# Cached keys' 32x32 blocks by way of HBM in place of sixteen copies inside SBUF

## The diff under test

The sixteen copies of each step from `kv_raw` to `key_blocks` are replaced by one store of the gathered keys (128 rows x 4 x 128 values, 256 KB) to an internal HBM tensor and four loads of 64 KB from it, each of which fills 32 partitions of the block buffer in runs of 32 values (128 bytes). There are two HBM slots and two block buffers in SBUF: the old one and the first half of `down`, free once the LoRA is done. A load waits for the turn of the step two before it, not of the last step. The gather waits for the store of two steps before it in place of the copies.

```diff
--- before.py
+++ after.py
@@ -35,6 +35,7 @@
 HALF = NK // 2
 ADAPTERS, RANK = 8, 16
 RUNS = PSIZE // KT
+BLOCK = 32
 STEPS = HK * NB
 QW = REP * P
 KVW = 2 * P
@@ -125,7 +126,6 @@
         positions = sb("positions", [P, NB])
         chosen = sb("chosen", [P, NB])
         lora_bt = sb("lora_bt", [P, CH, P])
-        key_blocks = lora_bt[:].rearrange("p c n -> p (c n)")
         lora_at = sb("lora_at", [P, HID])
         down = sb("down", [P, TOK])
         xt_hi = sb("xt_hi", [P, CH, TOK], F32R)
@@ -144,8 +144,10 @@
         from_run = sb("from_run", [P, KT - 1])
         head_row = sb("head_row", [P, 1])
         rows_now = sb("rows_now", [P, 2], I32)
+        key_rows = nc.dram_tensor("key_rows", (2, P, KT * P), F32, kind="Internal").ap()
         kv_raw = sb("kv_raw", [P, 2, KT + 1, KVW])
         key_turned = lora_at
+        key_blocks = [lora_bt[:].rearrange("p c n -> p (c n)"), down[:, 0:L]]
         kt_hi = sb("kt_hi", [P, NK], F32R)
         kt_lo = sb("kt_lo", [P, NK], F32R)
         v_hi = sb("v_hi", [P, 2, KT + 1, P], F32R)
@@ -223,8 +225,8 @@
         kq_lo, p_lo, o_lo, acc_done = sem("kq_lo"), sem("p_lo"), sem("o_lo"), sem("acc_done")
         masked, bias_ready, inv_ready = sem("masked"), sem("bias_ready"), sem("inv_ready")
 
-        blocks_moved, blocks_turned, keys_hi, keys_lo = (
-            sem("blocks_moved"), sem("blocks_turned"), sem("keys_hi"), sem("keys_lo"))
+        keys_stored, keys_loaded = sem("keys_stored"), [sem("keys_loaded0"), sem("keys_loaded1")]
+        blocks_turned, keys_hi, keys_lo = sem("blocks_turned"), sem("keys_hi"), sem("keys_lo")
         v_hi_ready = sem("v_hi_ready")
         v_split, k_summed, k_ready, q_ready, p_scaled = (
             sem("v_split"), sem("k_summed"), sem("k_ready"), sem("q_ready"), sem("p_scaled"))
@@ -281,19 +283,31 @@
             sp.dma_start(xt[:, :, half:TOK], x_t[:, :, half:TOK]).then_inc(x_loaded[2], 16)
             sp.dma_start(w_in[:, :, 0:QW], w_first[:, :, 0:QW]).then_inc(w_loaded, 16)
 
-            def move_blocks(s):
+            def store_keys(s):
 
                 sp.wait_ge(gathered[s.slot], gather_count(s))
+                if (s - 2).real:
+                    sp.wait_ge(keys_loaded[s.slot], 64 * (s.at // 2))
+                sp.dma_start(key_rows[s.slot].rearrange("p (q n) -> p q n", q=KT),
+                             kv_raw[:, s.slot, 0:KT, 0:P]).then_inc(keys_stored, 16)
+
+            def load_keys(s):
+
                 if s.at == 0:
                     sp.wait_ge(down_done, 2)
+                elif s.at == 1:
+                    sp.wait_ge(up_done, 2 * CH)
                 else:
-                    sp.wait_ge(blocks_turned, s.count(1, 0))
-                for j in range(P // 32):
-                    for a in range(P // 32):
-                        sp.dma_start(key_blocks[32 * j:32 * j + 32, :].rearrange("p (q a c) -> p q a c", q=KT, a=P // 32)[:, :, a, :],
-                                     kv_raw[32 * a:32 * a + 32, s.slot, 0:KT, 32 * j:32 * j + 32]).then_inc(blocks_moved, 16)
-
-            move_blocks(Step(0))
+                    sp.wait_ge(blocks_turned, (s - 2).count(1, 1))
+                sp.wait_ge(keys_stored, s.count(16, 16))
+                rows = key_rows[s.slot].rearrange("(a x) (q n) -> x q a n", x=BLOCK, q=KT)
+                for j in range(P // BLOCK):
+                    part = slice(j * BLOCK, (j + 1) * BLOCK)
+                    sp.dma_start(key_blocks[s.slot][part, :].rearrange("x (q a c) -> x q a c", q=KT, c=BLOCK),
+                                 rows[:, :, :, part]).then_inc(keys_loaded[s.slot], 16)
+
+            store_keys(Step(0))
+            load_keys(Step(0))
 
             def body(i):
                 fetched = i + 3
@@ -301,7 +315,8 @@
                     wait_weights(sp, 0, IN_PIECES)
                     sp.dma_start(w_raw[:, 0:REP * HID], w_o[0]).then_inc(w_loaded, 16)
                 if fetched.real:
-                    move_blocks(fetched)
+                    store_keys(fetched)
+                    load_keys(fetched)
                 if i.real and i.batch == 1 and i.group + 1 < HK:
                     wait_weights(sp, i.group, PIECES)
                     sp.dma_start(w_raw[:], w_qkv[i.group + 1]).then_inc(w_loaded, 16)
@@ -690,10 +705,10 @@
 
             def turn_blocks(s):
 
-                dve.wait_ge(blocks_moved, s.count(256, 256))
+                dve.wait_ge(keys_loaded[s.slot], 64 * (s.at // 2 + 1))
                 if s.at:
                     dve.wait_ge(keys_lo, s.count(1, 0))
-                nc.vector.transpose(key_turned[:], key_blocks).then_inc(blocks_turned, 1)
+                nc.vector.transpose(key_turned[:], key_blocks[s.slot]).then_inc(blocks_turned, 1)
 
             def lo_new_key(s):
                 dve.wait_ge(kq_hi, s.count(2, 1))
@@ -919,7 +934,7 @@
         def _(pool):
             def gather(s):
 
-                pool.wait_ge(blocks_moved, (s - 2).count(256, 256))
+                pool.wait_ge(keys_stored, (s - 2).count(16, 16))
                 pool.wait_ge(v_split, (s - 2).count(1, 1))
                 if s.batch == 0:
                     pool.wait_ge(head_row_ready, s.at // NB)
```

## The program it belongs to

```python
x = x + einsum('bnr,bor->bno', einsum('bni,bri->bnr', x, B[ids]), A[ids])
q, k, v = x @ Wq.T, x @ Wk.T, x @ Wv.T                  # split into heads
q, k = rope(rmsnorm(q, q_norm_w), pos), rope(rmsnorm(k, k_norm_w), pos)
kc = k_cache[block_table].reshape(bsz, 512, 8, 128)     # vc from v_cache the same
k_all, v_all = concat([kc, k]), concat([vc, v])
scores = einsum('bqhd,bkhd->bhqk', q, k_all) * SCALE    # keys past cache_seqlens masked
x = x + einsum('bhqk,bkhd->bqhd', softmax(scores), v_all) @ Wo.T
```

## Where the time went without the edit

| | before |
|---|---|
| median of 3 runs | 1196.74 us (1196.16 to 1200.01) |
| the profiled execution's own time | 1197.25 us |
| its span | 1195.4 us |
| mean granted TensorE clock | 0.987 of full speed |
| busy: TensorE matmul | 1116.4 us (93%) |
| busy: VectorE | 924.3 us (77%) |
| busy: ScalarE | 756.0 us (63%) |
| busy: GpSimd | 724.0 us (61%) |
| DMA traffic | 163089 packets, 77.96 MB, of which 149280 packets under 512 bytes |
| HBM read, written | 57.67 MB, 2.10 MB |

### Its profile

How to read it: one execution, slowest core, us unless ns; L and a number is a source line. 1 busy time by engine, 2 the same in 40 slices (tenths; PEclk the granted TensorE clock), 3 DMA queues, 4 the chain that set the end, 5 groups by cost and what they waited for, 6 DMA issues and landing times.

```text
span 1195.4 us, 21138 instructions
## 1 busy us (share of the span) xinstructions
PE 1116.4 (93%) x6464; PEld 969.5 (81%) x6464; DVE 924.3 (77%) x2680; ACT 756.0 (63%) x2144; POOL 724.0 (61%) x829
## 2 busy tenths in 40 slices
PE   5779999999999999999999999999999999999997
PEld 2568887888888888888888888888888888888886
DVE  8777788778868778787877778787787877878774
ACT  3365576666656567666757657666676756766663
POOL 7564665665755666565665657565565646756651
PEclk9899999999999999999999999999999999999999
DMA  5213212232122321331221321323123231132120
GB/s 199 66 34 101 51 36 84 50 89 51 48 72 51 103 46 39 85 101 39 50 84 37 102 50 36 86 50 104 36 50 85 43 96 48 36 86 50 37 70 27
DMA packets 163089, 77.96 MB, mean 65 GB/s; under 512 B 149280, under 2 KB 149920, under 8 KB 161056
## 3 DMA queue, kind: packets, MB, share of 16 engines
q1 hardware_dynamic: 153760, 43.05, 15.6%
q0 software_dynamic: 9216, 33.56, 8.8%
HBM read 57.67 MB, written 2.10 MB: 50 GB/s over the span
## 4 chain that ended last, share of the span: by engine, by line
PE 18%; SPq 13%; DMA 10%; issue 3%; POOL 3%; DVE 3%; ACT 1%; POOLq 0%; ACTq 0%
SPq L293 13%; DMA kv_raw<-kv,rows_now 7%; DMA lora_bt<-kv_raw 3%; PE proj_ps L324 3%; PE score_ps L390 3%; PE proj_ps L326 3%; PE proj_ps L325 3%; PE turn_ps L404 2%; PE o_ps L324 2%; PE o_ps L326 2%; PE o_ps L325 1%; POOL v_lo L945 1%; DVE pt_lo L711 1%; POOL v_hi L943 1%; ACT probs L549 1%
## 5 line engine op out<-in xcount | busy, mean ns | idle before, releaser
L972 POOL TENSOR_SCALAR probs<-probs,row_inv 128x640 f32<-128x640 f32 x256 | 207.2, 811 | 299.4 <-DVE row_inv L733 299.2
L549 ACT ACTIVATE probs<-probs,row_bias,inv_rms 128x640 f32<-128x640 f32 x256 | 234.9, 918 | 138.0 <-DVE row_bias L728 137.6
L544 ACT ACTIVATE pt_hi<-turn_ps 128x512 fp32r<-128x512 f32 x320 | 188.4, 590 | 157.1 <-PE turn_ps L404 157.1
L711 DVE TENSOR_TENSOR pt_lo<-turn_ps,pt_hi 128x512 fp32r<-128x512 f32 x320 | 213.0, 679 | 24.7 <-ACT pt_hi L544 22.4
L721 DVE CUSTOM_DVE_ANT_0 probs<-score_ps,mask 128x640 f32<-128x640 f32 x256 | 208.7, 815 | 8.0 <-PE score_ps L390 1.1
L324 PE MATMUL proj_ps<-wqkv_hi,xt_hi 128*128 128x256 f32 (+1 forms) x512 | 181.7, 355 | 7.1 <-DVE xt_lo L825 7.1
L404 PE MATMUL turn_ps<-const,probs 128*128 128x128 f32 x1280 | 182.7, 274 | 1.4 <-POOL probs L972 1.2
L324 PE MATMUL o_ps<-pt_hi,v_hi 128*128 128x512 f32 x320 | 135.6, 424 | 49.6 <-DVE pt_lo L711 49.2
L326 PE MATMUL proj_ps<-wqkv_hi,xt_lo 128*128 128x256 f32 (+1 forms) x512 | 175.2, 342 | 0.0
L325 PE MATMUL proj_ps<-wqkv_lo,xt_hi 128*128 128x256 f32 (+1 forms) x512 | 174.3, 340 | 0.0
L404 PEld LDWEIGHTS turn_ps<-const,probs 128*128 128x128 f32 x1280 | 154.0, 141 | 20.4 <-POOL probs L972 1.4
(11 more groups left out here) (107 smaller groups left out, 2382.9 us busy)
## 6 DMA issues: line engine op xcount, KB each, us to landing
lora_bt<-kv_raw SPq DMA_DIRECT2D x1024, 16.0 KB
w_raw<-w_qkv SPq DMA_DIRECT2D x7, 1536.0 KB, 6.8
w_raw<-w_o SPq DMA_DIRECT2D x8, 1024.0 KB, 5.1
out<-acc SPq DMA_DIRECT2D x8, 256.0 KB, 2.2
probs<-x_t SPq DMA_DIRECT2D x2, 512.0 KB, 4.9
probs<-x_t SPq DMA_DIRECT2D x1, 1024.0 KB, 10.6
w_raw<-w_qkv SPq DMA_DIRECT2D x1, 1024.0 KB, 13.7
kv_raw<-kv,rows_now POOLq DMA_INDIRECT x64, 4.5
```

The costliest lines, as they stand in the source:

```text
L544: nc.scalar.activation(pt_hi[:, (s.at + k) % 2, :], turn_ps[:, k % 2, :], ACT.Copy).then_inc(p_hi, 1)
L549: nc.scalar.activation(row, row, ACT.Exp, bias=row_bias[:, s.slot, h:h + 1], scale=inv_rms[:, s.slot, h:h + 1], accum_out=row_sum[:, s.slo ...
L711: nc.vector.tensor_tensor(pt_lo[:, slot, :], turn_ps[:, k % 2, :], pt_hi[:, slot, :].bitcast(F32), ALU.subtract).then_inc(p_lo, 1)
L972: nc.gpsimd.tensor_scalar(row, row, row_inv[:, s.slot, h:h + 1], 1.0, ALU.mult, ALU.mult).then_inc(p_scaled, 1)
```

## Timing with the edit

New time over old: 0.9533, so faster.

| | before | after |
|---|---|---|
| median | 1197.64 us (1196.16 to 1200.01, 4 runs) | 1141.74 us (1141.72 to 1142.64, 4 runs) |
| ratio after/before | | 0.9533, 95% interval 0.9516 to 0.9551 |
| span of the profiled execution | 1195.4 us | 1140.0 us |
| mean granted TensorE clock | 0.987 | 0.991 |
| TensorE busy, and the rest of the span | 1116.4, 79.0 us | 1104.2, 35.8 us |

The account below looks back on a forecast made before the run. The prediction took TensorE to bound the kernel first and a transfer chain second. Of some 42 us of TensorE idle time it took about 36 us: 1197 - 36 = 1161 us, range 1145 to 1192.

Parts of the forecast that it names:

- The chain of transfers: SyncE's queue, gather to key blocks: one store and four loads cut 16.4 us to 12.3 to 15.3 us.
- Which wait goes: VectorE's 59.6 us for key blocks and TensorE's 49.2 us for `pt_lo` are one delay; most of it should go.
- The second buffer and the gather's own wait: Key-block fetch: loads can start before the previous turn, and the gather no longer waits for the copies; no separate size.
- The headroom: TensorE in the steady stretch: about 20 us idle per 520, some 42 us over 64 steps, is the next limit.
- The discount: Steps where VectorE also splits weights stay late, so about 36 us of the 42 us reaches the end.
- The rival, slower: 128-byte HBM reads cost some 100 ns each, making the chain 20.7 us or more: about 1240 us; chance of slower 0.10.

## Afterwards

### Why the prediction was right in direction and too small

The prediction took 36 us off, to 1161 us, and said 1145 us at the lowest; 55.9 us came off, to 1141.7 us. The main cause of the measured outcome is the number of transfers that SyncE's queue issues for one step. An issue took 0.60 us for 16 KB (0.64 us from one to the next) and 0.63 us for 64 KB, so sixteen of them made the time from the gather's issue to the key blocks 16.4 us, where the pipeline asks for the blocks 15.3 us after it (13.3 us in one step of each head). With half of the sixteen copies left out and nothing else changed (it leaves out half of the key blocks) the kernel took 1141.76 us, the same as the changed kernel's 1141.74 us; with sixteen loads of 16 KB in place of four of 64 KB on the new way over HBM it took 1365.29 us.

- **The chain of transfers, right in what shortens it, a little too long.** The prediction said that gather, sixteen issues and landing, 16.4 us, would become 12.3 to 15.3 us. It is 11.4 us in the step looked at: 4.26 us to the store, 2.66 us to the first load, three issues of 0.65 us, and 2.5 us from the last issue to its landing (11.7 us at the median of the steps). The lower end counted a fourth issue, though the landing already runs from the start of the last one, and a gather of 4.86 us, where the median landing is 4.4 us. The upper end was an allowance for slow reads of 128 bytes from HBM, and that price did not show, nor the 100 ns of its slower case, for which it had no row: a packet of the queue takes 0.208 x 16 x 1140.0 us / 175264 = 21.6 ns on average, where it was 19.4 ns. The mean includes the store and the weights, so it gives no price for one kind of packet; what bounds it is the landing, 2.5 us for a load of 512 blocks and 2.1 us for one of 128 in the kernel with sixteen loads.
- **Which wait goes, right.** The prediction took VectorE's 59.6 us for the blocks and TensorE's 49.2 us for `pt_lo` as one delay handed on. After the change VectorE's is gone and TensorE's is 5.8 us.
- **The second buffer and the gather's own wait, wrong as helpers.** The prediction counted on loads that can start before the last turn. Two buffers with the sixteen copies measured 1.0006 of the kernel before, and the new way with one buffer 1142.38 us. The last turn is over 2.1 us or more before the gather lands. The gather's earlier release has no run of its own, but with eight copies that wait is still in place and the gain is whole; and in the kernel before, the gather's preparation was put down to the copies in 20 steps for 3.4 us together, 0.17 us each, as much as it waits where GpSimd's own split releases it.
- **The headroom, mis-sized: this is the step that failed.** The prediction read TensorE's idle time, 20 us in 520, as all that could be won, 42 us over the steps. Measured, 55.5 us came out of them, 13.5 us more: with the 6 us of the next point that is the whole error of 19 us. Idle is not all that a stall costs. Over the whole execution TensorE's idle time fell by 43.2 us (79.0 to 35.8), close to those 42 us, but its busy time fell by 12.2 us as well (1116.4 to 1104.2) with the same 6464 matmuls. Of these, 5 us at most are clock: between 60 us and the end the kernel before has four stretches of 10 us at a granted clock of 0.83 and the kernel after one, and each costs up to 0.17 x 10 = 1.7 us. In one of them TensorE was idle for 1.5 us of 3, and the 7 us after that ran at 0.80 and 0.73. The other 7 us or more I put down to the tails of matmuls: alone, one is busy for about 0.4 us, in a row they start 0.23 us apart, so a tail that is not overlapped counts as busy at each stall. That share is argued, not shown. The work done shows it: in 500 us from 600 the kernel before has 2829 matmuls, the kernel after 2980. The gain in such a stretch is 500 x (1 - 2829/2980) = 25 us, where idle time shows 21. That takes the trace of after; but a better reading was in the trace of the kernel before alone, in the period of a step that no late turn delays, here from one value split to the next:

```profile
601.61 0.72 POOL L943 TENSOR_SCALAR v_hi<-kv_raw 128x640 fp32r<-128x640 f32 x1
...
618.34 0.72 POOL L943 TENSOR_SCALAR v_hi<-kv_raw 128x640 fp32r<-128x640 f32 x1 [0.68 <-PE o_ps L326]
```

That is 16.73 us, and many of its steps have 16.7 us, where the mean of its steps is 17.67 us: 61 x (17.67 - 16.73) = 57 us to be won.

- **The discount, wrong.** The prediction took 6 us off the 42, for steps in which VectorE also splits weights and would stay late. It does not: after the change TensorE is idle for 0.2 us in 500, with the weight splits of several heads among them.
- **The rival, slower, did not happen.** It wanted 100 ns for each small packet from HBM and 20.7 us for the chain. With sixteen loads in place of four, a chain of 20.4 us was measured (19.2 us at the median), and that kernel took 1365.29 us, not the 1240 us that the prediction gave it: its waits for blocks were 5.5 us in every second step, and TensorE's busy time grew too, by 66.7 us, at a granted clock of 0.918.

How the chain's 1.1 us over the 15.3 us became 0.91 us a step (17.67 us before, 16.76 us after) is read from the traces and was not tested by itself: where no turn is late, the next gather is issued 1.45 us after the turn starts, but in the kernel before, beside a late turn, it is issued up to 1 us ahead of it, so the next turn is late by less or not at all. That kernel runs in such pairs for long stretches (16.7 us, then mostly 18 to 19.5 us a step). The time against the number of copies shows the knee: 1199.82 us with sixteen (16.4 us of chain), 1160.05 with fourteen (15.1 us), 1145.02 with twelve (13.8 us), 1141.76 with eight (11.2 us). These chains are worked out, 16.4 us less 0.645 us for each copy left out; the medians of the traces are 15.2, 13.8 and 10.9 us.

The section "Issuing engines are not separate DMA queues" of the Trainium skill's page "DMA: Bandwidth & Descriptors" says that the sequencer's time to initiate a DMA "is usually small relative to the DMA itself". This case differs, and the measurement decides: one issue took 0.60 us beside 1.85 us to landing, but issues come one after another while the landings overlap with them, so the sixteen copies are 9.65 us from the first issue to the last in a chain of 16.4 us, and only the last landing, 1.85 us, comes on top.

### What to carry to other kernels

Add up the issues of a queue between two waits, by their count and not by their bytes: many small transfers that are cheap for the DMA engines (15.6% of their time here, for the whole queue) can still be the longest part of a chain. Compare such a chain with the time that the pipeline leaves for it, since what lies under it is free, and only what lies over it delays the steps. And size the headroom of a stalled engine by the work done in a window (matmuls per microsecond, or the period of a step that nothing delays), because its busy time also holds tails and clock lost to the stalls. A wait that a queue is said to have, here 146.6 us for the turn, is worth nothing if another wait behind it ends later.

### What the runs showed of the hardware that was not expected

- The issue cost of a transfer on SyncE's queue hardly grew with its size or its number of blocks: 0.60 us (median) for 128 blocks of 128 bytes in 16 KB, 0.63 us for 512 blocks in 64 KB, 0.55 us for the 256 KB store.
- Now and then one issue is longer: 20 of the 1024 in the kernel before took 1.1 to 1.9 us, and one in the chain of the kernel with sixteen loads 1.77 us, where the others took 0.54 to 0.60 us. At a threshold as near as this one that is enough to make a step late.
- Every transfer carries packets of its own: with 704 transfers fewer (1024 copies against 64 stores and 256 loads) there are 149280 - 138016 = 11264 packets under 512 bytes fewer, 16 for each, though the blocks of 128 bytes are as many as before. With sixteen loads in place of four, 768 transfers more, there are 150304 - 138016 = 12288 more, again 16 for each.
- A stall costs twice. With sixteen loads in place of four, TensorE's idle time grew by 156.8 us (from 35.8 to 192.6 us), and its busy time by 66.7 us with the same matmuls, at a granted clock of 0.918 in place of 0.991.
